# A recommendation kernel: the biases of its opening made by small matmuls, the first gather ahead, and the first pair's tower one step later

### What is the reference?

```python
dense_out = jnp.maximum(dense_features @ dw1 + db1, 0.0) @ dw2 + db2            # 1024 x 32
idx = jnp.argmax(sparse_features[:, :, None] == tokenizers[None, None, :], axis=2)
gathered = emb_tables[jnp.arange(7)[None, :], idx]                               # 1024 x 7 x 64
h = jnp.maximum(jnp.einsum('bfe,feh->bfh', gathered, sw1) + sb1, 0.0)
sparse_out = jnp.einsum('bfh,fho->bfo', h, sw2) + sb2                            # 1024 x 7 x 32
concat = jnp.concatenate([dense_out, sparse_out.reshape(1024, -1)], axis=1)      # 1024 x 256
flattened = jnp.einsum('bi,bj->bij', concat, concat).reshape(1024, -1)           # 1024 x 65536
logits = jnp.maximum(flattened @ pw1 + pb1, 0.0) @ pw2 + pb2                     # pw1 is 65536 x 512
return jax.nn.sigmoid(logits).squeeze()
```

### What was edited?

The bias of the dense features' first layer becomes a 14th row of its weights, met by a lane of ones in the padded input. The second bias is loaded as one row of 32 values, spread by three copies of VectorE, and turned into four per-lane columns by four one-column matmuls; the three loads of GpSimd that put it on 128 lanes go. ScalarE copies the first layer's weights, VectorE the transposed input. The quarters of step 0 get their lower factor from matmuls with ScalarE's addition (one from VectorE) and no longer by shuffles. Most of the zero matmuls go, the order of step 0's products is another, and the bias of the big product is added within it. Loads of the opening change places in their queues. The first pair's tower moves from step 3 to step 4; the other two stay in steps 9 and 14, and the step that first reads each pair's features stays too.

```diff
 
-    TOWER_STEPS = (3, 9, 14)
...
-
-            with nc.allow_non_contiguous_dma(reason="a few hundred values"):
-                pool.dma_start(bias_lane[:, 3:4], bass.AP(db2.tensor, 0, [[0, 16], [1, 8], [1, 1]])
-                               ).then_inc(bias_lower0_loaded, 16)
-                pool.dma_start(bias_lane[:, 0:1], bass.AP(db2.tensor, 16, [[1, 16], [0, 8], [1, 1]])
-                               ).then_inc(bias_lane_loaded, 16)
-                pool.dma_start(bias_lane[:, 1:2], bass.AP(db2.tensor, 0, [[0, P // S_OUT], [1, S_OUT], [1, 1]])
-                               ).then_inc(bias_lane_loaded, 16)
...
@@ -499,19 +502,17 @@
         @block.scalar
         def _(act):
             act.dma_start(query[:], sparse.rearrange("(p t) f -> p t f", t=BT)).then_inc(query_loaded, 16)
+            load_first_weights(act, 0, w_ji)
             act.wait_ge(ones_ready, 1)
             nc.scalar.activation(sigmoid_warm[:], ones[0:1, :], ACT.Sigmoid)
-            with nc.allow_non_contiguous_dma(reason="a few hundred values"):
-                act.dma_start(bias1_d[:], bass.AP(db1.tensor, 0, [[0, NH], [1, E], [1, 1]])).then_inc(bias_d_loaded, 16)
-            for u in range(2):
-                load_first_weights(act, u, w_ji)
-
-            act.wait_ge(dense_transposed, 1)
-            nc.scalar.copy(dense_t[:].rearrange("p a n -> p (a n)"), psum[:, 0, 0:2 * P]).then_inc(dense_t_ready, 1)
-            act.wait_ge(bias_d_loaded, 16)
+            act.dma_start(bias_src, bass.AP(db2.tensor, 0, [[0, 1], [1, S_OUT]])).then_inc(bias_src_loaded, 16)
+
+            act.wait_ge(w1_d_loaded, 2 * 16)
+            for q in range(1, 4):
+                nc.scalar.copy(w1_d[32 * q:32 * q + K_DENSE, :], w1_d[0:K_DENSE, :]).then_inc(w1_d_copied, 1)
+            load_first_weights(act, 1, w_ji)
             act.wait_ge(dense_layer1, 4)
-            nc.scalar.activation(hidden_d[:, 0:2 * P], psum[:, 2, 0:2 * P], ACT.Relu, bias=bias1_d[:]
-                                 ).then_inc(hidden_d_ready, 1)
+            nc.scalar.activation(hidden_d[:, 0:2 * P], psum[:, 2, 0:2 * P], ACT.Relu).then_inc(hidden_d_ready, 1)
...
-            act.wait_ge(bias_lower0_loaded, 16)
-            for h in range(NH):
-                lower_lanes(h)
-            early_heads(0)
+            act.wait_ge(bias_d_ready, 1)
+            lower_lanes(0, 0, 1)
             act.wait_ge(early_w_sum, 1)
             nc.scalar.copy(w_head[:, 0, 0, :], w_ij[:, 0, 0, :]).then_inc(early_w_head, 1)
-            act.wait_ge(bias_lane_loaded, 2 * 16)
-            lower_rows(0)
+            early_heads(0)
+            for h in range(NH):
+                lower_lanes(1, h, 4 + h)
             early_heads(1)
             act.wait_ge(w_summed, 1)
             nc.scalar.copy(w_head[:, 0, 1, :], w_ij[:, 0, 1, :]).then_inc(w_head_ready, 1)
+            early_heads(2)
+            lower_rows(0)
+            early_heads(3)
             lower_rows(1)
-            early_heads(2)
             act.wait_ge(lane_ready, NH)
             act.dma_start(feat_rows(0, [[1, S_OUT]]), rows[0:S_OUT, 0, 1, :]).then_inc(feat_stored[0], 16)
-            early_heads(3)
 
...
@@ -671,16 +670,29 @@
             dve.wait_ge(pool_consts, 1)
             v.tensor_tensor(row[:], found[:], table_start[:], ALU.add).then_inc(rows_ready, 1)
 
+            dve.wait_ge(dense_transposed, 1)
+            v.tensor_copy(dense_t[:].rearrange("p a n -> p (a n)"), psum[:, 0, 0:2 * P]).then_inc(dense_t_ready, 1)
+            dve.wait_ge(bias_src_loaded, 16)
+            v.tensor_copy(bias_line[:, 0:2 * P].rearrange("p (u a r) -> p u a r", u=2, r=8),
+                          bias_src[:, 0:16].rearrange("p (u r) -> p u r", u=2).unsqueeze(2)
+                          .to_broadcast([1, 2, P // 8, 8])).then_inc(bias_src_ready, 1)
+            v.tensor_copy(bias_line[:, 2 * P:3 * P].rearrange("p (a r) -> p a r", r=8),
+                          bias_src[:, 16:32].unsqueeze(2).to_broadcast([1, 16, 8])).then_inc(bias_src_ready, 1)
+            v.tensor_copy(bias_line[:, 3 * P:4 * P].rearrange("p (a r) -> p a r", r=S_OUT),
+                          bias_src.unsqueeze(1).to_broadcast([1, P // S_OUT, S_OUT])).then_inc(bias_src_ready, 1)
             dve.wait_ge(w2_d_loaded, 16)
-            v.tensor_copy(w2_lane_d[:, 2, :].rearrange("p (q r) -> p q r", r=8),
+            v.tensor_copy(w2_lane_d[:, 0, :].rearrange("p (q r) -> p q r", r=8),
                           w2_d[:, 0:8].unsqueeze(1).to_broadcast([P, P // 8, 8])).then_inc(w2_lane_ready, 1)
-            v.tensor_copy(w2_lane_d[:, 0, :].rearrange("p (a r) -> p a r", r=8),
+            v.tensor_copy(w2_lane_d[:, 2, :].rearrange("p (a r) -> p a r", r=8),
                           w2_d[:, 16:32].unsqueeze(2).to_broadcast([P, 16, 8])).then_inc(w2_lane_ready, 1)
-            dve.wait_ge(bias_d_loaded, 16)
             dve.wait_ge(dense_layer1, 4)
-            v.tensor_scalar(hidden_d[:, 2 * P:HALF], psum[:, 3, 0:2 * P], bias1_d[:], 0.0, ALU.add, ALU.max
+            v.tensor_scalar(hidden_d[:, 2 * P:HALF], psum[:, 3, 0:2 * P], 0.0, None, ALU.max
                             ).then_inc(hidden_d_ready, 1)
-            v.tensor_copy(w2_lane_d[:, 1, :].rearrange("p (q r) -> p q r", r=S_OUT),
+            dve.wait_ge(bias_d_done, 1)
+            v.tensor_copy(bias_d[:], psum[:, 4, 0:4]).then_inc(bias_d_ready, 1)
+            v.tensor_copy(w2_lane_d[:, 1, :].rearrange("p (q r) -> p q r", r=8),
+                          w2_d[:, 8:16].unsqueeze(1).to_broadcast([P, P // 8, 8])).then_inc(w2_lane_ready, 1)
+            v.tensor_copy(w2_lane_d[:, 3, :].rearrange("p (q r) -> p q r", r=S_OUT),
                           w2_d[:].unsqueeze(1).to_broadcast([P, P // S_OUT, S_OUT])).then_inc(w2_lane_ready, 1)
 
...
 
-            def spread_product(n):
-                u, h = QUARTERS[n]
-                dve.wait_ge(lane_ready, h + 1)
-                v.stream_shuffle(prod[:, 0, u, cols(h)], rows[:, 0, 1, cols(h)], spread_mask(0, u)
-                                 ).then_inc(early_spread, 1)
-                dve.wait_ge(early_spread, n - 1)
-                ins = upper_product(u, h)
-                if n < 3:
-                    ins.then_inc(early_prod, 1)
-                else:
...
 
-            dve.wait_ge(bias_lane_loaded, 2 * 16)
-            direct_product(0)
+            dve.wait_ge(bias_d_ready, 1)
+            dve.wait_ge(seed_done, 2)
+            v.tensor_scalar(prod[:, 0, 0, cols(1)], psum[:, 0, :], bias_d[:, 0:1], None, ALU.add
+                            ).then_inc(lower0_dve, 1)
             early_sum(0)
-            direct_product(1)
+            upper_product(0)
+            upper_product(1)
+            dve.wait_ge(tok_loaded, 16)
+            dve.wait_ge(pool_consts, 2)
+            v.scalar_tensor_tensor(out=tok_bad[:], in0=tok[:], scalar=0.0, in1=tok_want[:], op0=ALU.add,
+                                   op1=ALU.not_equal, accum_out=tok_bad_any[:]).then_inc(tok_checked, 1)
             dve.wait_ge(early_w_head, 1)
             v.tensor_tensor(w_tail[:, 0, 0, :], w_ij[:, 0, 0, :], w_head[:, 0, 0, :].bitcast(F32), ALU.subtract
                             ).then_inc(early_w_tail, 1)
             early_sum(1)
-            dve.wait_ge(tok_loaded, 16)
-            dve.wait_ge(pool_consts, 2)
-            v.scalar_tensor_tensor(out=tok_bad[:], in0=tok[:], scalar=0.0, in1=tok_want[:], op0=ALU.add,
-                                   op1=ALU.not_equal, accum_out=tok_bad_any[:]).then_inc(tok_checked, 1)
-            spread_product(2)
-            spread_product(3)
             dve.wait_ge(bad_summed, 1)
-            v.tensor_copy(bad_count[:], psum[0:1, 5, 0:1]).then_inc(bad_ready, 1)
-            dve.wait_ge(bad_ready, 1)
+            v.tensor_copy(bad_count[:], psum[0:1, 3, 0:1]).then_inc(bad_ready, 1)
+            upper_product(2)
+            upper_product(3)
             dve.wait_ge(w_head_ready, 1)
             v.tensor_tensor(w_tail[:, 0, 1, :], w_ij[:, 0, 1, :], w_head[:, 0, 1, :].bitcast(F32), ALU.subtract
                             ).then_inc(w_tail_ready, 1)
             for n in range(4):
                 early_tails(n)
             sum_weights(1)
+            dve.wait_ge(lane_ready, NH)
             spread_lower(1)
             bad = dve.value_load(bad_count[0:1, 0:1], min_val=0, max_val=CARD)
...
             pe.wait_ge(w1_d_copied, 3)
             pe.wait_ge(dense_t_ready, 1)
             for h in range(NH):
                 for j in range(2):
                     q = 2 * h + j
-                    at = slice(32 * q, 32 * q + D_DENSE)
+                    at = slice(32 * q, 32 * q + K_DENSE)
                     pe.matmul(psum[E * h:E * h + E, 2 + j, 0:2 * P], w1_d[at, :],
                               dense_t[at].rearrange("p a n -> p (a n)"), start=True, stop=True).then_inc(dense_layer1, 1)
-            keep_warm(3, 5)
+
+            pe.wait_ge(ones_ready, 1)
+            pe.wait_ge(bias_src_ready, 3)
+            for n in range(4):
```

(256 more changed lines are left out.)

### What does the profiler show before the change?

How to read it: one execution, slowest core, us unless ns; L and a number is a source line. 1 busy time by engine, 2 the same in 40 slices (tenths; PEclk the granted TensorE clock), 3 DMA queues, 4 the chain that set the end, 5 groups by cost and what they waited for, 6 DMA issues and landing times.

```text
span 1431.5 us, 15255 instructions
## 1 busy us (share of the span) xinstructions
PE 1425.1 (100%) x6315; PEld 1171.9 (82%) x6315; DVE 1199.8 (84%) x1078; ACT 392.3 (27%) x301; POOL 78.8 (6%) x67
## 2 busy tenths in 40 slices
PE   9999999999999999999999999999999999999999
PEld 6787878888888888888888888888888888888887
DVE  7986988888888888888888888888888888888885
ACT  4423233222222322222232222223223222222321
POOL 6870000000000000000000000000000000000000
PEclk9999999999999999999999999999999999999999
DMA  7572743342242333333234223342322422234420
GB/s 198 144 204 66 226 138 117 105 129 88 93 142 88 118 106 114 103 114 106 88 115 147 89 88 102 107 144 89 115 90 88 135 100 88 92 108 123 147 88 1
DMA packets 69930, 162.49 MB, mean 114 GB/s; under 512 B 12298, under 2 KB 12298, under 8 KB 69902
## 3 DMA queue, kind: packets, MB, share of 16 engines
q1 hardware_dynamic: 67116, 158.74, 34.8%
q0 software_dynamic: 1888, 1.84, 0.7%
q10 hardware_dynamic: 898, 1.60, 0.4%
HBM read 161.10 MB, written 1.05 MB: 113 GB/s over the span
## 4 chain that ended last, share of the span: by engine, by line
PE 99%; DMA 0%; POOL 0%; ACT 0%; DVE 0%; issue 0%; POOLq 0%; DVEq 0%; ACTq 0%
PE psum L924 98%; DMA bias_lane<-in_L_rec_db 0%; PE psum L1047 0%; PE psum L1055 0%; PE psum L1039 0%; PE psum L957 0%; PE psum L1017 0%; PE psum L1005 0%; DVE prod L641 0%; POOL bias_lane L455 0%; DVE tower_in_t L873 0%; ACT x_head L547 0%; ACT w_head L558 0%; POOL bias_lane L457 0%; PE psum L997 0%
## 5 line engine op out<-in xcount | busy, mean ns | idle before, releaser
L924 PE MATMUL psum<-w_head,x_head 128*128 128x512 f32 x2056 | 494.0, 390 | 1.4 <-ACT w_head L558 1.4
L924 PE MATMUL psum<-w_tail,x_head 128*128 128x512 f32 x2056 | 495.1, 390 | 0.0
L924 PE MATMUL psum<-w_head,x_tail 128*128 128x512 f32 x2056 | 493.5, 389 | 0.0
L924 PEld LDWEIGHTS psum<-w_head,x_tail 128*128 128x128 f32 x2056 | 385.7, 188 | 83.0 <-issue 3.3
L924 PEld LDWEIGHTS psum<-w_tail,x_head 128*128 128x128 f32 x2056 | 386.2, 188 | 81.9 <-issue 2.4
L924 PEld LDWEIGHTS psum<-w_head,x_head 128*128 128x128 f32 x2056 | 386.5, 188 | 81.4 <-ACT w_head L558 1.6
L524 ACT CAST w_head<-w_ij 128x1024 fp32r<-128x1024 f32 x128 | 134.6, 1052 | 953.3 <-PE psum L924 953.2
L716 DVE STREAM_SHUFFLE prod<-rows 128x1024 f32<-128x1024 f32 x252 | 327.0, 1354 | 0.0
L697 DVE TENSOR_TENSOR w_tail<-w_ij,w_head 128x1024 fp32r<-128x1024 f32 x128 | 156.3, 1221 | 196.1 <-ACT w_head L524 196.1
L703 DVE TENSOR_TENSOR x_tail<-prod,x_head 128x2048 fp32r<-128x2048 f32 x128 | 293.5, 2293 | 3.9 <-ACT x_head L529 3.9
L728 DVE TENSOR_TENSOR prod<-prod,rows 128x2048 f32<-128x2048 f32 x125 | 288.7, 2309 | 0.0
(11 more groups left out here) (89 smaller groups left out, 84.7 us busy)
## 6 DMA issues: line engine op xcount, KB each, us to landing
w_ij<-in_L_rec_pw SPq DMA_DIRECT2D x257, 256.0 KB, 3.0
w_ji<-in_L_rec_pw SPq DMA_DIRECT2D x119, 512.0 KB, 4.8
rows<-features_dram SPq DMA_DIRECT2D x39, 512.0 KB
w_ji<-in_L_rec_pw SPq DMA_DIRECT2D x15, 256.0 KB, 5.3
rows<-features_dram SPq DMA_DIRECT2D x28, 128.0 KB
tower_in<-in_L_rec_emb_tables,row POOLq DMA_INDIRECT x48, 4.6
features_dram<-feat ACTq DMA_DIRECT2D x3, 256.0 KB, 2.9
w_ji<-in_L_rec_pw ACTq DMA_DIRECT2D x2, 256.0 KB, 6.5
```

Source lines behind the costliest of these rows:

```text
L924: return pe.matmul(psum[:, bank, :], x[:, parity, u, bank * P:(bank + 1) * P], w[:, parity, u, :], start=start, stop=stop)
```

### What were the times without the change?

| what | value |
|---|---|
| time, median of 3 runs | 1441.53 us (1432.41 to 1441.6) |
| the profiled execution's own time | 1433.17 us, span 1431.5 us |
| TensorE (PE) busy | 1425.1 us, 100% of the span |
| VectorE (DVE) busy | 1199.8 us, 84% |
| ScalarE (ACT) busy | 392.3 us, 27% |
| 48 products of a step, at the mean of the chain | 126 products in 28.80 us |
| TensorE's granted clock, by stretches | 1.00 in 0 to 10 us, 0.66 in 10 to 20 us, 1.00 after |
| VectorE's idle time for a read of feature rows (L716) | 13.8 us in all |

### Did it help?

Change in run time: +0.64%.

The changed kernel takes 1444.55 us (median of 12 runs, 1442.68 to 1445.15); the kernel before, in 12 runs, 1432.59 us (1432.2 to 1441.6). The ratio is 1.0064, with a 95% interval of 1.0045 to 1.0082 (the two medians alone give 1.0083): slower by over half a per cent. Three of the twelve runs of the kernel before took 1441.44 to 1441.6 us and the other nine 1432.2 to 1432.83 us; no trace shows a long one, so what makes it longer stays open. The profiled execution of the changed kernel took 1443.0 us with a span of 1441.3 us, 9.8 us more than the span before. In the changed kernel L931 are the products (L924 before), L916 the second dense layer (L906 and L911), L1014 the first category's transposes (L997).

What follows compares the result with a forecast made beforehand. The prediction took TensorE to set the end, counting only its start and waits. Opening -4 us, wait +7.4 us and clock +1 us summed to about +4 us, giving 1444 us, range 1432 to 1451 us.

Steps and rivals of the forecast that it cites:

- TensorE sets the end and only its waits count: Behind the opening TensorE's products follow one another at 28.80 us for 126; only a later start or waits count.
- the later tower makes TensorE wait ahead of step 6: First pair's features come 10.88 us later against 3.46 us of slack, so TensorE waits 7.4 us, never returned.
- the clock costs about 1 us more: Behind TensorE's wait ahead of step 6, a fall of the granted clock may add about 1 us.
- the opening ends about 4 us earlier: Opening: first product about 2 us earlier, gathers some 0.7 us earlier, steady stream (26.52 us before) about 4 us earlier.
- The sum: Whole kernel: -4 us opening, +7.4 us wait, +1 us clock, about +4 us; predicted 1444 us.
- the rows come back quickly: First pair's feature rows return much quicker, the wait vanishes: 1437 us, or 1428 us; chance 0.04 of over 1% faster.

### Why the time was met and one step of the sum failed

The main cause of the measured loss is the tower's later step. The first pair's features are used first in step 6; with their tower in step 4 the rows land 10.85 us later, x_head of step 6 turns from 3.46 us early to 8.23 us late, and behind that wait 16 products take 6.03 us and not 3.79 us. With the tower put back into step 3 and all else of the change kept, the kernel took 1433.31 us beside 1433.0 us of the kernel before; with the tower alone moved in the kernel before, 1443.81 us. From the start of the steady stream to the end of the span, three profiles with the tower in step 3 took 1404.98, 1405.00 and 1405.06 us and two with it in step 4 1415.64 and 1415.83 us, each with old and new openings among them: the later tower costs 10.6 to 10.9 us.

- That TensorE sets the end and only its waits count: right. The wait, the slow products behind it and the earlier start add up to 9.66 of the 9.8 us between the two profiled spans.
- That the later tower makes TensorE wait ahead of step 6, 10.88 us of delay less 3.46 us of slack, 7.4 us: right in mechanism, a little short. The waits measured were 8.23 us in the changed kernel and 7.94 us with the tower alone. In the changed kernel step 4 ended 0.81 us earlier than before, but the rows came 10.85 us later all the same, as the store of the features landed 4.09 us after its issue and 2.9 us before the change.
- That the clock costs about 1 us more: the size was off. The 16 products at the lower clock cost 2.24 us in the changed kernel and 2.78 us with the tower alone (6.57 for 3.79 us). With 64 zero matmuls put into the wait they took 3.92 us, so it is the idling that costs this. The Trainium skill states it so ("TensorE: Matmul & The Clock Gate", Part 1): TensorE's clock is gated to half when it idles. The trace agrees: the granted clock is 0.50, the 1.2 GHz level, from 96 to 100 us, behind the wait.
- That the opening ends about 4 us earlier, with the first product 2 us earlier and the transposes waiting on gathers that come sooner: this step failed. Between the two profiles it was 0.86 us, and with the tower back the whole opening is worth nothing that can be measured (ratio 1.0005, 0.9985 to 1.0025; 4 us less would be 0.997). Even the 0.86 us is not shown to be the change's: the old opening began the stream at 26.52 and 25.57 us in two executions, the new one at 25.66, 27.53 and 28.10 us in three. Three things stood against a shorter opening. The first layer now waits for the row of the first bias and ScalarE's copies behind it: it starts at 5.55 us for 4.61 us. The 12 matmuls of the second dense layer took 4.54 us and not 2.85 us as before, at a granted clock of 0.50 to 0.69 from 8 to 12 us, so that the first product started at 12.71 us for 12.52 us. And the gathers set a floor for a faster opening, though TensorE did not wait for them in the changed kernel's own profile. They began 1.21 us earlier, but the last was issued at 14.27 us, before at 14.31 us. In the old opening, in the profile with the tower alone moved, TensorE waited 1.48 us for these gathers up to 20.01 us and the stream began at 25.57 us. With the tower back and seven more warm-up matmuls, which held the clock up, the new opening reached 25.34 us, 0.23 us earlier than that.
- The sum, +4 us on 1441.53 us, gives a time that the measured 1444.55 us meets, but by luck, as two errors cancel. The median of three runs that it started from, two of them among the runs of about 1441.5 us, lies 9 us above the 1432.59 us of twelve runs, and the change itself cost 9 to 12 us and not 4 us. The missing part is the opening's 3 us and the 1.2 us of the clock's price, with about 0.8 us of wait.
- That the rows come back quickly, as the way to the faster side: did not happen. From its issue to the rows' first use the read took 11.39 us in the changed kernel (77.71 to 89.10 us) and 11.74 us in the kernel before (66.51 to 78.25 us).

The two gathers that lost most of GpSimd's lead are seen beside VectorE's adds. Timeline of GpSimd in the changed kernel:

```profile
8.25 0.94 POOL L471 DMA_INDIRECT first_in<-in_L_rec_emb_tables,row  x1 [0.30 <-issue]
9.50 1.41 POOL L471 DMA_INDIRECT first_in<-in_L_rec_emb_tables,row  x1 [0.30 <-issue]
11.21 0.94 POOL L471 DMA_INDIRECT first_in<-in_L_rec_emb_tables,row  x1 [0.30 <-issue]
12.46 1.51 POOL L471 DMA_INDIRECT first_in<-in_L_rec_emb_tables,row  x1 [0.30 <-issue]
14.27 0.94 POOL L471 DMA_INDIRECT first_in<-in_L_rec_emb_tables,row  x1 [0.30 <-issue]
```

and of VectorE in the same time:

```profile
9.41 0.68 DVE L654 TENSOR_TENSOR w_ij<-w_ij,w_ji 128x512 f32<-128x512 f32 x1
...
12.47 0.68 DVE L654 TENSOR_TENSOR w_ij<-w_ij,w_ji 128x512 f32<-128x512 f32 x1
```

The issues that overlap these adds take 1.41 and 1.51 us, the others shown 0.94 us. That the adds slow them is only this coincidence, and another execution speaks against it: with the tower back and seven more warm-up matmuls, the same add ran from 9.60 to 10.28 us, all of it within an issue from 9.43 us that took 0.95 us. So what slowed the two stays open. The Trainium skill ("GPSIMD Engine Reference", section 1, Specifications) states that GpSimd shares its SBUF interfaces with VectorE and contends with VectorE instructions that have two SBUF inputs. The rows of 1.41 and 1.51 us agree with that, the 0.95 us does not show it.

### What carries over to other kernels?

When a producer is moved by one step, look for the step that first uses its output and measure the slack there: here a delay of 10.88 us met a slack of 3.46 us, and the rest, and more, became a wait of the busy engine. Count what a wait costs behind it too: here 8.2 us of idling cost some 2.2 us more in products at half clock, of which zero matmuls in the wait gave 2.1 us back. And before a shorter opening is booked, ask what else ends at the same time: a bias load gone from the chain was worth nothing measurable here, as the clock and, behind it, the gathers held the next stage where it was.

### What did the runs show of the hardware?

The slow stretch in the new opening has a length that differs from execution to execution of the same instructions: the 12 matmuls of the second dense layer took 4.54 us in the changed kernel and 5.48 us with the tower back, at the same place in the program, and 2.85 us with seven more warm-up matmuls ahead of them. In the execution with the tower back the records of the granted clock say 1.00 all through, 0 to 14 us, while the matmuls that make the bias columns (8 in the trace) took 1.86 us for 1.05 us in the changed kernel. There records and durations do not fit together; durations near twice as long are what the lower of the two clock levels, 1.2 for 2.4 GHz, would give, but no run here settles it.
